# First-neighbour rows copied by ScalarE, and places for further neighbours shared by four tiles

**Profile.** How to read it: one execution, slowest core, us unless ns; L and a number is a source line. 1 busy time by engine, 2 the same in 40 slices (tenths; PEclk the granted TensorE clock), 3 DMA queues, 4 the chain that set the end, 5 groups by cost and what they waited for, 6 DMA issues and landing times.

```text
span 780.3 us, 21576 instructions
## 1 busy us (share of the span) xinstructions
PE 649.9 (83%) x8727; PEld 576.0 (74%) x8727; DVE 585.9 (75%) x1602; ACT 469.3 (60%) x565; POOL 375.6 (48%) x379
## 2 busy tenths in 40 slices
PE   0479888789879899869899988688989998997992
PEld 0257676677768778758677776588989998997992
DVE  6646878777968978858888887788559759758873
ACT  4889889788979999969999997632220002002001
POOL 4006777777677667775767677660004004004000
PEclk9999999999989999979999999899999999999997
DMA  9735766665755757655756754660051033000001
GB/s 326 246 122 188 278 225 205 251 234 193 279 210 195 276 206 261 240 187 203 271 199 233 264 182 138 228 247 1 2 194 49 2 119 125 1 2 9 20 1 30
DMA packets 36817, 129.52 MB, mean 166 GB/s; under 512 B 6752, under 2 KB 19296, under 8 KB 32624
## 3 DMA queue, kind: packets, MB, share of 16 engines
q1 hardware_dynamic: 22288, 104.99, 35.8%
q0 software_dynamic: 10272, 21.06, 8.8%
q10 hardware_dynamic: 4160, 2.10, 0.9%
HBM read 107.09 MB, written 21.04 MB: 164 GB/s over the span
## 4 chain that ended last, share of the span: by engine, by line
PE 31%; issue 22%; POOL 18%; DVE 15%; ACT 7%; DMA 4%; POOLq 2%; DVEq 0%; ACTq 0%; SPq 0%
POOL G L391 18%; PE psB L810 12%; PE psA L810 11%; DVE weights L1183 6%; DMA G<-h_rows,idx 3%; DVE acc L938 3%; PE psB L702 3%; ACT arena L429 3%; PE psA L673 1%; PE psA L663 1%; ACT arena L442 1%; ACT r_all L456 1%; ACT arena L436 1%; PE psB L685 1%; POOLq L408 1%
## 5 line engine op out<-in xcount | busy, mean ns | idle before, releaser
L391 POOL DMA_INDIRECT G<-h_rows,idx x321 | 339.0, 1056 | 171.9 <-issue 147.0
L702 PE MATMUL psB<-h,arena 128*128 128x128 bf16 x3072 | 218.6, 223 | 39.2 <-DVE acc L938 36.5
L702 PEld LDWEIGHTS psB<-h,arena 128*128 128x128 fp8e4 x3072 | 186.4, 100 | 75.9 <-DVE acc L938 56.0
L1183 DVE SCALAR_TENSOR_TENSOR weights<-r_all,lam,arena 128x1024 f32<-128x1024 f32 x128 | 178.9, 1428 | 39.8 <-PE psA L810 21.5
L938 DVE TENSOR_TENSOR acc<-acc,psB 128x512 f32<-128x512 f32 x224 | 152.0, 678 | 57.5 <-PE psB L702 56.3
L442 ACT ACTIVATE arena<-psA 128x1024 fp8e4<-128x1024 f32 x128 | 131.3, 1026 | 32.9 <-PE psA L673 32.1
L436 ACT ACTIVATE arena<-psA 128x1024 fp8e4<-128x1024 bf16 x128 | 130.5, 1027 | 22.4 <-PE psA L663 20.9
L810 PE MATMUL psA<-Whg,weights 128*128 128x129 f32 x1024 | 120.2, 280 | 10.5 <-DVE weights L1183 10.5
L810 PEld LDWEIGHTS psA<-Whg,weights 128*128 128x128 f32 x1024 | 118.7, 196 | 12.3 <-issue 10.3
L810 PE MATMUL psB<-Whg,weights 128*128 128x129 f32 x1024 | 115.9, 275 | 8.3 <-DVE weights L1183 8.3
L810 PEld LDWEIGHTS psB<-Whg,weights 128*128 128x128 f32 x1024 | 114.8, 192 | 9.4 <-issue 5.5
(11 more groups left out here) (139 smaller groups left out, 542.2 us busy)
## 6 DMA issues: line engine op xcount, KB each, us to landing
arena<-in_adj SPq DMA_DIRECT2D x32, 2048.0 KB
maskT_rows<-arena SPq DMA_DIRECT2D x32, 512.0 KB
arena<-maskT_rows SPq DMA_DIRECT2D x4, 4096.0 KB, 14.3
G<-h_rows,idx POOLq DMA_INDIRECT x321
x_sb<-in_x SPq DMA_DIRECT2D x4, 512.0 KB, 6.1
h_rows<-r_all ACTq DMA_DIRECT2D x4, 512.0 KB, 6.0
out<-h SPq DMA_DIRECT2D x3, 512.0 KB, 3.2
out<-h SPq DMA_DIRECT2D x2, 256.0 KB, 2.3
```

The costliest lines, as they stand in the source:

```text
L391: pool.indirect_dma_start(G[:, b, k, :], None, h_ext, bass.IndirectOffsetOnAxis(ap=idx[:, b, k:k + 1], axis=0), bounds_check=N + P - 1, oo ...
L702: last = pe.matmul(p_G[c % 2][:, s * P:(s + 1) * P], first[:, t % 2, j, :], h3[:, j, part, :], start=part == 0, stop=part == 2)
L1183: V.scalar_tensor_tensor(weights[:, n % WB, :].rearrange("p (i r) -> p i r", i=SB), r_all[:, SP_ROWS * s:SP_ROWS * (s + 1)].rearrange("p ( ...
```

**Timings so far.**

- median of 3 runs: 781.99 us (781.17 to 782.86)
- profiled execution: 782.47 us, span 780.3 us
- TensorE (PE) busy: 649.9 us, 83%
- VectorE (DVE) busy: 585.9 us, 75%
- ScalarE (ACT) busy: 469.3 us, 60%
- GpSimd (POOL) busy: 375.6 us, 48%
- chain of work that ended last: PE 31%, issue 22%, POOL 18%, DVE 15%, ACT 7%, DMA 4%

**Computes.**

```python
def reference(x, adj, W, a):                     # x [4096,128] f32, adj [4096,4096] int32, 0/1, density 1/256
    h = max(layernorm(x), 0)
    nbr = max over neighbours j (adj[i,j] != 0) of h[j]     # 0 for a row without neighbours
    x = x + nbr
    h = max(layernorm(x), 0)
    Wh = h @ W
    e = leaky_relu(Wh @ a[:128] + (Wh @ a[128:]).T, 0.2)
    attention = softmax(where(adj > 0, e, -9e15), axis=1)
    return x + elu(attention @ Wh)
```

**Patch.** A tile keeps 8 places of its own for further neighbours, and each row has 8 more places that are shared by its four tiles of a group. All 8 own gathers of a tile are issued without a condition. The entries past the eighth of the four tiles are coded with the number of their tile, the largest 8 codes are taken, and GpSimd fetches 2 to 8 shared places once a group. VectorE multiplies each shared row with a 0/1 flag of its tile and takes the maximum, for each of the four tiles and each of the 8 places (`share`); adding to `x` and the moments are done for a group at a time. Places are no longer cleared by ScalarE for each tile. The first chunk of a tile's first-neighbour rows is copied from PSUM into `acc` by ScalarE (`copy_first`) and no longer by VectorE. The steps of a group (norm, products) run about two tiles later, those of the last two groups later among the first attention weights.

```diff
-SURE = 8
+OWN = 8
+OVER = SLOTS - OWN
+SHARED = 8
+SURE = 2
...
-        G = sb("G", [P, 2, SLOTS, D])
+        G = sb("G", [P, T, D])
+        own_rows = G[:, 0:2 * OWN].rearrange("p (b k) d -> p b k d", b=2)
+        shared_rows = G[:, 2 * OWN:T].rearrange("p (b k) d -> p b k d", b=2)
         acc = sb("acc", [P, 3, GB, D])
         half_max = sb("half_max", [P, 2 * D])
-        row_max = sb("row_max", [P, D])
+        row_max = sb("row_max", [P, 2, GR, D])
...
-            def tell_landed(t):
-
-                sp.wait_ge(lists_ready, t + 1)
-                count = sp.value_load(landed[0:1, t % 2:t % 2 + 1], min_val=16, max_val=16 * SLOTS * T)
-                sp.wait_ge(gathered[t % 2], count)
-                sp.sem_inc(rows_landed, 1)
+            def tell_landed(g):
+
+                sp.wait_ge(shared_listed, g + 1)
+                count = sp.value_load(landed[0:1, g % 2:g % 2 + 1], min_val=16, max_val=16 * SHARED * NG)
+                sp.wait_ge(shared_gathered[g % 2], count)
+                sp.sem_inc(shared_landed, 1)
...
-            def gather(b, k):
+            def gather_own(t, k):
+                b = t % 2
                 pool.indirect_dma_start(
-                    G[:, b, k, :], None, h_ext, bass.IndirectOffsetOnAxis(ap=idx[:, b, k:k + 1], axis=0),
-                    bounds_check=N + P - 1, oob_is_err=False).then_inc(gathered[b], 16)
-
-            def gather_while(b, k, n):
+                    own_rows[:, b, k, :], None, h_ext, bass.IndirectOffsetOnAxis(ap=idx[:, b, k:k + 1], axis=0),
+                    bounds_check=N + P - 1, oob_is_err=False).then_inc(own_landed[b], 16)
+
+            def gather_shared(g, k):
+                b = g % 2
+                pool.indirect_dma_start(
+                    shared_rows[:, b, k, :], None, h_ext, bass.IndirectOffsetOnAxis(ap=shared_idx[:, b, k:k + 1], axis=0),
+                    bounds_check=N + P - 1, oob_is_err=False).then_inc(shared_gathered[b], 16)
+
+            def gather_while(g, k, n):
                 with pool.If(n > k):
-                    gather(b, k)
-                    if k + 1 < SLOTS:
-                        gather_while(b, k + 1, n)
-
-            with pool.Fori(0, T // 2) as i:
-                for b in range(2):
-                    pool.wait_ge(lists_ready, 2 * i + b + 1)
-                    pool.wait_ge(zeroed, 2 * i + b + 1)
-                    pool.sem_inc(turn, 1)
-                    for k in range(SURE - 2):
-                        gather(b, k)
-                    n = pool.value_load(n_slots[0:1, b:b + 1], min_val=0, max_val=SLOTS)
-                    for k in range(SURE - 2, SURE):
-                        gather(b, k)
-                    gather_while(b, SURE, n)
+                    gather_shared(g, k)
+                    if k + 1 < SHARED:
+                        gather_while(g, k + 1, n)
+
+            for t in range(T):
+                g, q = t // GR, t % GR
+                pool.wait_ge(lists_ready, t + 1)
+                if t >= 2:
+                    pool.wait_ge(merged, t - 1)
+                for k in range(OWN):
+                    gather_own(t, k)
+                if q == GR - 1:
+                    pool.wait_ge(shared_listed, g + 1)
+                    if g >= 2:
+                        pool.wait_ge(sharing, GR * SHARED * (g - 1))
+                    n = pool.value_load(n_slots[0:1, g % 2:g % 2 + 1], min_val=0, max_val=SHARED)
+                    for k in range(SURE):
+                        gather_shared(g, k)
+                    gather_while(g, SURE, n)
...
-            def zero(t):
-                if t >= 2:
-                    act.wait_ge(merged, t - 1)
-                act.memzero(G[:, t % 2, SURE:, :]).then_inc(zeroed, 1)
+            def copy_first(t):
+
+                act.wait_ge(first_ready, NB * t + 1)
+                if t == 0:
+                    act.wait_ge(zeros_stored, 16)
+                if t >= 3:
+                    act.wait_ge(merging, 3 * (t - 3) + 2)
+                act.activation(acc[:, t % 3].rearrange("p s d -> p (s d)"), p_G[0], ACT.Copy).then_inc(first_copied, 1)
...
-                if NB * t + c >= 2:
-                    pe.wait_ge(first_used, NB * t + c - 1)
+                if c == 2:
+                    pe.wait_ge(first_copied, t + 1)
+                elif t or c > 2:
+                    pe.wait_ge(first_used, NM * t + c - 2 if c > 2 else NM * t - 1 + c)
...
-            def turn_counts(t):
-                pe.wait_ge(counted, t + 1)
-                pe.matmul(p_key[0:1, KEYS:KEYS + P], counts[:, t, 1:2], ident[:], start=True, stop=True).then_inc(most_turned, 1)
+            def turn_counts(g):
+                pe.wait_ge(pooling, len(POOL) * (g + 1))
+                pe.wait_ge(counted, min(GR * (g + 1) + 1, T))
...
-                dve.wait_ge(first_ready, NB * t + c + 1)
-                if c == 0:
-                    V.tensor_copy(acc_of(t), p_G[0]).then_inc(first_used, 1)
-                else:
-                    dve.wait_ge(first_used, NB * t + c)
+                if c:
+                    dve.wait_ge(first_ready, NB * t + c + 1)
+                    if c == 1:
+                        dve.wait_ge(first_copied, t + 1)
+                    else:
+                        dve.wait_ge(first_used, NM * t + c - 1)
                     V.tensor_tensor(acc_of(t), acc_of(t), p_G[c % 2], ALU.max).then_inc(first_used, 1)
...
+                V.tensor_scalar(empty[:], listed[:, 0:OWN], NONE, None, ALU.is_lt, ALU.add, accum_out=n_empty[:, t:t + 1])
+                V.tensor_scalar(taken[:], listed[:, OWN:], NONE, None, ALU.is_ge, ALU.add, accum_out=n_over[:, t:t + 1]).then_inc(listing, 1)
...
+                V.scalar_tensor_tensor(idx[:, t % 2, :], empty[:], zero_row[:], node[:, 0:OWN], ALU.mult, ALU.max).then_inc(lists_ready, 1)
+
+            def store(t):
+
+                V.scalar_tensor_tensor(code[:, t % GR, :], node[:, OWN:], float(N * (t % GR) + 1), taken[:], ALU.add, ALU.mult).then_inc(listing, 1)
+
+            def choose(g):
+                wait_list(GR * g + GR - 1, "stored")
+                V.max(chosen[:], code[:].rearrange("p q k -> p (q k)")).then_inc(pooling, 1)
+
+            def number(g):
+                wait_pool(g, "chosen")
+                V.tensor_scalar(less[:], chosen[:], -1.0, None, ALU.add)
+                V.tensor_scalar(none_left[:], chosen[:], 0.5, None, ALU.is_lt)
+                V.tensor_scalar(some_left[:], chosen[:], 0.5, None, ALU.is_gt, ALU.add, accum_out=n_shared[:, g:g + 1]).then_inc(pooling, 1)
+
+            def split_number(g):
+                wait_pool(g, "numbered")
+                V.tensor_scalar(shared_node[:], less[:], N - 1, None, ALU.bitwise_and)
+                V.tensor_scalar(of_tile[:], less[:], 12, None, ALU.logical_shift_right).then_inc(pooling, 1)
+
+            def own_tile(g):
+                wait_pool(g, "split")
+                V.scalar_tensor_tensor(shared_idx[:, g % 2, :], none_left[:], zero_row[:], shared_node[:], ALU.mult, ALU.max)
+                V.tensor_tensor(owner[:, g % 2], of_tile[:].unsqueeze(1).to_broadcast([P, GR, SHARED]), tile_no[:], ALU.is_equal).then_inc(pooling, 1)
+
+            def most_rows(g):
+                dve.wait_ge(most_turned, g + 1)
+                V.tensor_reduce(n_most[:], p_key[0:1, KEYS:KEYS + P], axis=X, op=ALU.max).then_inc(slots_known, 1)
+
+            def slots(g):
+                dve.wait_ge(slots_known, g + 1)
+                then(V.tensor_scalar(n_slots[:, g % 2:g % 2 + 1], n_most[:], float(SURE), float(SHARED), ALU.max, ALU.min))
+
+            def landing(g):
+                b = g % 2
+                then(V.scalar_tensor_tensor(landed[:, b:b + 1], n_slots[:, b:b + 1], 16.0, landed[:, b:b + 1],
+                                            ALU.mult, ALU.add).then_inc(shared_listed, 1))
 
             def merge(t, part):
+                rows_of = own_rows[:, t % 2, part * GB:(part + 1) * GB, :].rearrange("p k d -> p (k d)")
                 if part == 0:
-                    dve.wait_ge(rows_landed, t + 1)
-                    dve.wait_ge(first_used, NB * (t + 1))
+                    dve.wait_ge(own_landed[t % 2], 16 * OWN * (t // 2 + 1))
+                    dve.wait_ge(first_used, NM * (t + 1))
+                    V.tensor_tensor(acc_of(t), acc_of(t), rows_of, ALU.max).then_inc(merging, 1)
                 else:
-                    wait_merge(t, f"part{part - 1}")
-                last = V.tensor_tensor(acc_of(t), acc_of(t), G[:, t % 2, part * GB:(part + 1) * GB, :].rearrange("p k d -> p (k d)"), ALU.max)
-                if part == SLOTS // GB - 1:
-                    last.then_inc(merged, 1)
-                else:
-                    last.then_inc(merging, 1)
+                    wait_merge(t, "part0")
+                    V.tensor_tensor(acc_of(t), acc_of(t), rows_of, ALU.max).then_inc(merged, 1)
 
...
+            def share(g, k):
+
+                b = g % 2
+                if k == 0:
```

(209 more changed lines are left out.)

79 lines of the change are left out of this document (32 added, 47 removed).

**Forecast.** The prediction took GpSimd to set the pace of the masking loop, at about 13.9 us a tile. It summed 782 - 22 (loop) + 4 (tail) = 764 us, range 750 to 780, with 0.87 for faster.

**Effect.** Run time went up by 8.1%.

The changed kernel takes 847.69 us (840.0 to 849.27, 4 runs) against 782.42 us (781.17 to 783.09): 1.0813 times the time before, interval 1.0755 to 1.0871. It is 8% slower. The profiled execution had a span of 838.3 us.

What follows compares the result with a forecast made beforehand.

Steps and rivals of the forecast that it cites:

- The step that failed is the one for the loop: Masking loop: about 13.2 us per tile, 0.7 us less, 31 x 0.7 = 22 us saved.
- Fewer gathers free GpSimd.: Masking loop: 8 gathers per tile plus 3 to 4 per four tiles, about 9 x 1.37 = 12.3 us; GpSimd stops binding.
- GpSimd sets the pace, so a lighter one makes a tile 0.7 us shorter, 22 us in all.: Masking loop: GpSimd taken up for 149.2 of 160 us; once lighter, tiles take about 13.2 us, saving 22 us.
- The 13.9 us from which the prediction started: Steady masking loop before the change: time per tile, taken as about 160/11.5 = 13.9 us.
- ScalarE loses 1.07 us a tile and gains 0.6 us, which is a gain.: Masking loop: ScalarE drops the 1.07 us clearing, gains a copy of about 0.6 us, 12.0 us per tile.
- VectorE goes from 11.3 to 11.8 us a tile.: Masking loop: VectorE loses about 2.9 us, gains about 3.4 us with shared operations of about 0.29 us, plus TensorE waits.
- The tail costs 4 us.: Behind the loop: 40 shared operations (11.6 us) among first weights, less four merges (2.7 us) and earlier landings; charged 4 us.
- The way to slower that was named: VectorE's longer chain becomes the pace at 13.9 us per tile, tail charge doubles: about 789 us; slower given 0.10.

**Why the prediction was wrong.**

It forecast 764 us (750 to 780); the kernel took 847.7 us, 8.1% more than before. The step that failed is the one for the loop: it took VectorE's waits for gathered rows as they were, let only the number of gathers fall, and so made a tile 0.7 us shorter. A tile became 1.9 us longer (14.35 to 16.26 us on average), because the gathers land later, which had no term in the sum. The main cause is this: **the bulk load of adjacency rows was let go ahead of the last gathers.** Before, SyncE waited in every tile for the gathers of the tile two back to tell VectorE of them, and issued the next 2 MB load only behind that wait. The change tells VectorE directly, SyncE's wait shrinks to one in four tiles, and the load goes out 0.37 us behind the store of a mask, ahead of the tile's last gathers. The last one then takes 6.6 us on average to land in every second tile instead of 2 to 3 us, and VectorE, and behind it the whole loop, waits for it: 72.9 us in all, up to 9.8 us at once, against 42.1 us before. With one wait put back on SyncE (called "loads held" from here on) the changed kernel takes 788.7 us, and the kernel before with SyncE's order alone changed takes 842.3 us. VectorE's waits for gathered rows in the whole of the changed kernel, and the same with the loads held (us in total, times, longest):

```profile
DVE acc L1124 <- DMA G<-h_rows,idx: 72.9, 15, 9.8
```

```profile
DVE acc L1126 <- DMA G<-h_rows,idx: 18.3, 6, 6.8
```

Of the 84 us between forecast and result, 59 are this. The other 25 are about the 22 us that a lighter GpSimd was to give, which the changed kernel does not show with the loads held either, and a tail twice as dear as forecast.

Point by point:

- *Fewer gathers free GpSimd.* Right: 283 gathers instead of 321, 8.8 a tile where 9 were reckoned, and its busy time fell from 375.6 to 331.7 us.
- *GpSimd sets the pace, so a lighter one makes a tile 0.7 us shorter, 22 us in all.* This part of the step was wrong too, apart from the loads. The chain of waits of one stretch (300 to 345 us) of the kernel before did run through GpSimd:

```profile
by line: issue 44.0%; POOL G L391 34.2%; PE psB L702 6.1%; DMA G<-h_rows,idx 5.4%; POOLq L408 2.4%; PE psA L663 2.1%; POOLq L391 1.6%; DVE acc L938 1.3%; PE psB L708 1.1%; DVE cand L962 1.1%; PE psA L673 0.9%; POOLq L396 0.6%; POOLq L401 0.
```

  But a pace that one engine holds for 93% of the time says nothing about how close the next one is. With the loads held, the chain of the changed kernel from 300 to 330 us has no GpSimd in its leading places:

```profile
by line: PE psB L749 21.7%; ACT arena L478 12.5%; ACT arena L471 12.0%; ACT arena L484 9.2%; PE psA L716 8.8%; PE psA L706 7.3%; ACT h L515 5.5%; issue 4.7%; PE psB L730 3.9%; PE psB L735 3.8%; PE psB L775 3.7%; ACT acc L493 3.0%; PE psB L7
```

  TensorE and ScalarE take turns there (L471 is the sign, L478 the mask copies, L484 the copies of the counts, L716 and L706 TensorE's counts and turns), and their cycle takes 13.4 us in the shortest tiles (but the last), where many tiles of the kernel before took 13.6. The mean tile took 14.45 us with the loads held and 14.35 us before: what GpSimd gave bought nothing. The 13.9 us from which the prediction started was itself low against that mean.
- *ScalarE loses 1.07 us a tile and gains 0.6 us, which is a gain.* The sum of its busy time was right and the conclusion wrong. The copy stands in ScalarE's order between two mask copies, ahead of the copies of TensorE's counts, and needs a chunk from TensorE first, while TensorE needs those copies: with the loads held, ScalarE waited 19.2 us of 300 for that chunk and TensorE 26.2 us for the copies of its counts (2.4 us before the change, 2.6 us with the copy back on VectorE). With the copy back on VectorE the kernel took 782.0 us instead of 788.7 us, about 7 us less after division by the runs of the kernel before beside each.
- *VectorE goes from 11.3 to 11.8 us a tile.* About right: counted over whole tiles, 4 to 27, it was busy for 11.5 us of a tile before and 12.0 us with the change. A shared operation took 346 ns, not 290 (0.4 us a tile), so other terms were somewhat too high. It did not set the time of the loop.
- *The tail costs 4 us.* Too low by half: the first attention stage went from 72.1 to 80.1 us. With the 32 shared operations of the last group spread over eight weights, and the steps behind them later, the stage went from 80.6 to 74.0 us and the kernel from 788.7 to 782.0 us (loads held in both).
- *The way to slower that was named* (VectorE becomes the pace at the old 13.9 us a tile, the tail costs 8 us, 789 us; 782 + 8 is 790) did not happen either. VectorE's busy time from 150 to 300 us fell from 122.2 to 114.4 us of 150; it was starved, not loaded.

What the prediction did not ask was which other work stood behind the wait that the change removes. The diff shows the change of `tell_landed`, which stood in SyncE's order ahead of the next load. SyncE's own row of waits in the kernel before shows how much it held that load back (us in total, times, longest):

```profile
SPq L288 <- DMA G<-h_rows,idx: 226.7, 32, 17.5
```

TensorE's clock adds to the loss and goes with the waits. From 40 us to its end the trace of before has 48.1 us at the lower level (1.2 GHz), the changed one 131.2 us, the changed one with the loads held 65.2 us. Twelve matmuls right behind a standstill of 6.2 us, the next twelve, and twelve more 2 us later, in the changed kernel, whose granted clock was 0.50 from 273.6 to 280.4 us and 1.00 after that:

```profile
276.54 1.46 PE L747 MATMUL psB<-h,arena 128*128 128x128 bf16 x12 [6.16 <-DVE acc L988]
...
278.65 1.49 PE L747 MATMUL psB<-h,arena 128*128 128x128 bf16 x12
...
280.61 0.83 PE L747 MATMUL psB<-h,arena 128*128 128x128 bf16 x12
```

The Trainium skill, "TensorE: Matmul & The Clock Gate", Part 1, lists a full and a half rate, 2.4 and 1.2 GHz, as the states of the clock gate; the trace agrees, with 1.00 and 0.50 as the only values. How many of the 65 us are the clock's was not separated.

Open: why the slow landings fall on every second tile rather than on each. A tile that waited may put its next load later against its gathers; that was not tried, and in the kernel before with SyncE's order alone changed they fall on even and odd tiles alike (23 of 32).

**What to carry to other kernels.**

A wait can do a second job: whatever stands behind it in an engine's order is paced by it. Before taking a wait off a queue that also issues transfers, read what that queue issues next and what will be in flight then; here a 2 MB load in each tile, freed about 6 us earlier, cost 59 us, and one wait put back on SyncE returned as much. And before counting the gain from relieving the busiest engine, look at how short the shortest tiles already are: before the change nine of 31 took 13.5 to 13.7 us and only six less, so a mean of 13.2 us asked for more than GpSimd's share. That is a warning and no proof of a floor.

**What the runs showed of the hardware.**

- A gather of 128 rows of 512 bytes keeps GpSimd for 1.00 us, 1.30 us from one to the next. Its last packet ended 2.1 us after its start at the least, and up to 7.4 us after it (8.6 us in the kernel before with SyncE's order alone changed) when a 2 MB load had been issued shortly before. The Trainium skill, "Perfetto Trace Analysis", on the DMA instruction of GpSimd, says that its recorded end is that of descriptor generation and not that of the data: the trace agrees, with 1.00 us beside 2.1 to 7.4 us.
- The first packet of a gather came 1.7 us after the instruction's start at the least, but 4.5 us after it for one that began 0.4 us behind the start of a load (at 278.91 us of the kernel before: 283.43 us). By then 89 of the load's 128 packets had begun. For the four gathers behind it the first packet took 4.8, 3.8, 2.8 and 1.95 us. The Trainium skill, "DMA: Bandwidth & Descriptors", Queues, rings and completion order, states that each of the 16 engines takes turns between its queues packet by packet, a packet being several descriptors. A load here is 128 pieces of 16 KB, 8 for each engine if they are spread evenly. As an estimate from that statement, one turn may then be most of a load; the delay fits that, but no run here varied the size of the load.
- The place of the slow landings counts for more than their number: before, changed and changed with the loads held have 64, 63 and 59, of which 1, 15 and 1 are a tile's last, and take 782.4, 847.7 and 788.7 us. The kernel before with SyncE's order alone changed has 86, 23 of them a tile's last, and takes 842.3 us.
